# A convolution applied behind its projection, records loaded in two parts, and the last squared sums taken early

**Profile.** One profiled execution on the slowest core, in us unless ns is written; L12 is line 12 of the kernel. 1 busy time (PEld: TensorE's weight loads), 2 busy tenths in 40 slices (PEclk: granted clock), 3 DMA queues, 4 the chain that ended last, 5 costly groups with the idle time before them and its releaser, 6 DMA issues.

```text
span 324.8 us, 5619 instructions; the slowest of 8 cores (316.2 to 324.8 us)
## 1 busy us (share of the span) xinstructions
PE 285.7 (88%) x1855; PEld 183.0 (56%) x1855; DVE 210.7 (65%) x672; ACT 174.8 (54%) x349; POOL 153.0 (47%) x218
## 2 busy tenths in 40 slices
PE   5499999999999676858696999999998999999994
PEld 4344334344444454545464668889643565577883
DVE  0359999999879379799999043201558877864200
ACT  1137667669745864654453554623666666553421
POOL 1229487878947748669897630000005344351000
PEclk9679999999999989899999899999999999999999
DMA  3890333414569734448986004800000000000000
GB/s 107 223 336 13 129 132 151 171 69 166 226 187 271 221 99 125 147 119 240 302 244 234 0 2 92 293 0 2 1 0 0 2 0 2 0 4 0 2 0 16
DMA packets 27247, 35.16 MB, mean 108 GB/s; under 512 B 2385, under 2 KB 22353, under 8 KB 25681
## 3 DMA queue, kind: packets, MB, share of 16 engines
q1 hardware_dynamic: 26930, 34.26, 33.2%
q10 hardware_dynamic: 288, 0.54, 0.4%
HBM read 26.20 MB, written 8.60 MB: 107 GB/s over the span
## 4 chain that ended last, share of the span: by engine, by line
PE 59%; POOL 13%; issue 10%; DVE 7%; DMA 6%; ACT 3%; SPq 0%; POOLq 0%; DVEq 0%; ACTq 0%
PE banks L1232 13%; PE banks L239 12%; POOL det L1061 4%; PE banks L1434 4%; PE banks L1206 3%; PE banks L1418 3%; DMA x<-in_x 3%; POOL wide L1062 2%; PE banks L401 2%; PE banks L457 2%; DMA ring<-psi 2%; PE banks L465 2%; POOL early L1062 2%; PE banks L1408 2%; POOL early L1042 2%
## 5 line engine op out<-in xcount | busy, mean ns | idle before, releaser
L239 PE MATMUL banks<-wide,valueT 128*128 128x512 f32 x128 | 58.4, 599 | 0.2 <-ACT u L535 0.2
L1717 POOL TENSOR_SCALAR pr<-pr,rs,sg 128x512 f32<-128x512 f32 (+1 forms) x32 | 20.9, 663 | 72.3 <-DVE rs L1625 72.3
L239 PEld LDWEIGHTS banks<-wide,valueT 128*128 128x128 f32 x128 | 23.7, 190 | 33.2 <-issue 32.1
L951 DVE TENSOR_TENSOR det<-banks,ring 128x1024 f32<-128x1024 f32 x32 | 37.9, 1214 | 2.2 <-DMA ring<-psi 2.2
L380 DVE SCALAR_TENSOR_TENSOR banks<-ring,beta,banks 128x64 f32<-128x64 f32 x128 | 35.6, 278 | 0.0
L617 POOL TENSOR_TENSOR spare<-spare 128x512 f32<-128x512 f32 (+3 forms) x40 | 27.5, 688 | 13.6 <-ACT spare L264 11.2
L1061 POOL TENSOR_TENSOR det<-det 128x256 f32<-128x256 f32 x32 | 23.4, 732 | 19.9 <-DVE det L951 19.9
L833 ACT COPY early<-banks 128x512 f32<-128x512 f32 x32 | 18.9, 591 | 24.2 <-PE banks L714 24.2
L377 DVE TENSOR_TENSOR banks<-banks,bc 128x64 f32<-128x64 f32 x128 | 29.1, 227 | 2.0 <-DVE ring L383 0.8
L711 PE MATMUL banks<-ident,det 128*128 128x128 f32 x64 | 14.0, 302 | 18.6 <-POOL det L1061 7.7
L1232 PE MATMUL banks<-bc 128*128 128x256 f32 x128 | 28.6, 380 | 0.0
(11 more groups left out here) (225 smaller groups left out, 578.6 us busy)
## 6 DMA issues: line engine op xcount, KB each, us to landing
ring<-psi SPq DMA_DIRECT2D x15, 768.0 KB, 8.1
psi<-ring SPq DMA_DIRECT2D x7, 1024.0 KB, 3.9
wide<-in_w_bc SPq DMA_DIRECT2D x4, 1024.0 KB, 11.2
bc<-in_f_h SPq DMA_DIRECT2D x2, 1024.0 KB, 10.5
wide<-in_f_h SPq DMA_DIRECT2D x2, 1024.0 KB, 7.3
bc<-in_wkv SPq DMA_DIRECT2D x1, 1024.0 KB, 10.2
ring<-psi SPq DMA_DIRECT2D x2, 384.0 KB, 6.8
bc<-in_f_w SPq DMA_DIRECT2D x3, 256.0 KB, 6.5
```

Source lines behind the costliest of these rows:

```text
L239: mm = pe.matmul(k.bank[4 + g % 2 * 2 + u][:], m["valueT"][:, c, t * P:(t + 1) * P], w_bc[:, c, o:o + 4 * HN], start=(c == 0), stop=(c == 1))
L951: dve.tensor_tensor(pp[:, q % 2].rearrange("p (i b k c n) -> p i b k c n", b=2, k=2, c=2, n=N), sc.unsqueeze(4).broadcast_to([P, G4, 2, 2, ...
L1717: pool.tensor_scalar(row, row, rs[:, g % 2, sl, h:h + 1], sg[:, sl, hd:hd + 1], ALU.mult, ALU.mult).then_inc(s["scaled"], 1)
```

**Old kernel.**

| | us |
|---|---|
| time, median of 3 runs (322.4 to 323.56) | 323.27 |
| the profiled execution | 326.47 |
| its span, slowest core (cores 316.2 to 324.8) | 324.8 |
| busy: PE, DVE, ACT, POOL | 285.7, 210.7, 174.8, 153.0 |
| granted TensorE clock from 6.6 to 11.4 us, 11.4 to 18.7 us, 18.7 to 21.3 us, 21.3 us on | 0.87, 0.50, 0.67, 1.00 |
| DVE products `det<-banks,ring`, mean of one, and of the scale ahead of it | 1.214, 0.682 |
| DVE busy in 102 to 112, 112 to 122, 122 to 132, 132 to 142, 142 to 152 us | 6.16, 6.28, 9.01, 8.37, 9.93 |

**Computes.**

```python
proj = einsum('btd,od->bto', x, W_in)          # gate 256, value 256, 2 parameters per head
conv = dw_bias + sum(xp[:, k:k + T] * dw_weight[:, k] for k in range(4))   # xp: value, padded by 3
value = silu(conv)
dt = clip(softplus(params[..., 0] + dt_bias), 1e-4, 0.1)
kd = 0.5 * sigmoid(params[..., 1]);  A = exp(A_log)
bc = einsum('bti,oi->bto', value, W_bc).reshape(B, T, H, 4, N)
bc = bc / (sqrt(sum(bc * bc, -1, keepdims=True)) + 1e-8)
# a step of the recurrence, H = 32 heads, N = 32 states, u = value
S = 1 / (1 + dt*k + dt*dt*A)
z = S * (z - dt*A*s + dt*(Bz*u));  s = s + dt*z + dt*(Bx*u)
y = Cz.z + Cx.s
y = (y + skip * value) * silu(gate);  out = y @ W_out.T
```

**Patch.** The convolution is applied behind the projection: TensorE projects the raw value once for each half, ScalarE multiplies by the last tap, and VectorE adds the other three with shifted multiply-adds. The tap weights are loaded as 128 x 2 x 4 numbers and no longer broadcast to 128 partitions; the small loads move from SyncE's queue to ScalarE's, behind which x and W_in stand first. TensorE runs 12 warm-up matmuls (each 128 x 128) instead of 9. The first two pairs' records are loaded in two parts: 112 tokens once seven blocks are stored, the last 16 tokens at the end; the last block is stored in two pieces and not three. The squares of pairs 12 to 14 are made in `front`, that of pair 15 at the first step of the mix; the sums of the last four pairs stand behind units 1, 3, 5 and 8 and not 6, 8, 12 and 14, the first late sum stands ahead of the first divide, and the second divide moves behind unit 4.

```diff
-LAST_PIECES = ((0, STEPS // 2), (STEPS // 2, STEPS // 4), (3 * STEPS // 4, STEPS // 4))
+LAST_PIECES = ((0, STEPS // 2), (STEPS // 2, STEPS // 2))
+SOONER = P - STEPS
+RL = 4
...
+FIRST_WARM = 12
...
-def windows(psi, t, first, lanes):
+def windows(psi, t, first, lanes, token=0, tokens=P):
 
     steps = P + 1
-    return bass.AP(tensor=psi.tensor, offset=(t * H + first) * steps * REC + 2 * N,
-                   ap=[[REC, P], [steps * REC, lanes], [1, WIN]])
+    return bass.AP(tensor=psi.tensor, offset=((t * H + first) * steps + token) * REC + 2 * N,
+                   ap=[[REC, tokens], [steps * REC, lanes], [1, WIN]])
+
+
+def slot_of(n):
+
+    return (n + RL - 1) % RL
+
+
+def load_tokens(sp, rec, psi, n, token, tokens, sem):
+
+    t, f = divmod(2 * n, HG)
+    sp.dma_start(rec[token:token + tokens, slot_of(n)], windows(psi, t, G4 * f, 2 * G4, token, tokens)).then_inc(sem, 16)
...
-    xn, dwb, wk, pick = cut(TILES, D), cut(DI, KC), cut(KC, DI), cut(LINKS, 2, P)
+    xn, conv, other, pick = cut(TILES, D), cut(2, T), cut(2 * T), cut(LINKS, 2, P)
...
-        sp.dma_start(alog[0:H, :], ins["A_log"]).then_inc(s["alog_loaded"], 16)
-        for t in range(TILES):
-            sp.dma_start(A[t * H:(t + 1) * H], ins["A_log"]).then_inc(s["A_loaded"], 16)
-        sp.dma_start(db[:], ins["db"]).then_inc(s["conv_loaded"], 16)
...
-            if i == NBLK - 2:
+            if i == NBLK - 3:
...
+            if i == NBLK - 2:
+
+                for r in range(RINGX):
+                    sp.wait_ge(stored[r], 16 * len(range(r, NBLK - 1, RINGX)))
+                for n in range(2):
+                    load_tokens(sp, rec_ring(m), scratch["psi"], n, 0, SOONER, loaded[slot_of(n)])
+        sp.wait_ge(stored[(NBLK - 1) % RINGX], 16 * (len(range((NBLK - 1) % RINGX, NBLK, RINGX)) + len(LAST_PIECES) - 1))
...
-        def tap_weights(tap):
-            dve.tensor_tensor(wk[:, tap], w_in[:, DI + PCOL:], dwb[:, :, tap], ALU.mult).then_inc(s["wk"], 1)
+        def add_tap(c, tap):
+
+            back = KC - 1 - tap
+            dve.wait_ge(s["tap"], 4 * c + back)
+            dve.scalar_tensor_tensor(out=conv[:, c, back:], in0=CONV[c][:, 0:T - back], scalar=dw[:, c, tap:tap + 1],
+                                     in1=conv[:, c, back:], op0=ALU.mult, op1=ALU.add).then_inc(s["tap"], 1)
 
         dve.wait_ge(s["dtb_loaded"], 16)
         dve.wait_ge(s["dk_ready"], 1)
         raw = DK[:, 0:TILES * PCOL].rearrange("p (t c) -> p t c", c=PCOL)[:, :, 0:H]
         dve.tensor_tensor(dt[:].rearrange("p (t h) -> p t h", h=H), raw,
                           dtb[:].unsqueeze(1).broadcast_to([P, TILES, H]), ALU.add).then_inc(s["biased"], 1)
...
-        dve.wait_ge(s["w_loaded"], 16)
-        dve.wait_ge(s["conv_loaded"], 32)
-        tap_weights(0)
         dve.wait_ge(s["exp2"], 2)
         dve.tensor_scalar(e2[:], e2[:], BIG, None, ALU.min).then_inc(s["capped"], 1)
-        tap_weights(1)
+        add_tap(0, 2)
         dve.wait_ge(s["ln2"], 2)
         dve.tensor_scalar(dt[:], e2[:, 0], DT_MIN, DT_MAX, ALU.max, ALU.min).then_inc(s["dt"], 1)
         dve.wait_ge(s["dt"], 1)
         dve.wait_ge(s["kd"], 1)
         dve.scalar_tensor_tensor(out=fm[:], in0=kd[:], scalar=K_MAX, in1=dt[:], op0=ALU.mult,
                                  op1=ALU.mult).then_inc(s["fm"], 1)
-        for tap in range(2, KC):
-            tap_weights(tap)
+        add_tap(0, 1)
+        add_tap(0, 0)
         dve.memset(low(-1)[:, 0], 0.0).then_inc(s["init"], 1)
         dve.memset(low(-1)[:, 1], 1.0).then_inc(s["init"], 1)
         for n in range(2):
             dve.wait_ge(s["exF"], n + 1)
             dve.tensor_tensor(ab[:, n], dt[:], ex[:, n], ALU.mult).then_inc(s["ab"], 1)
+        for tap in (2, 1, 0):
+            add_tap(1, tap)
         dve.reciprocal(rdt[:], dt[:]).then_inc(s["rdt"], 1)
...
-        def convolve(c, taps):
-            for tap in taps:
-                pe.wait_ge(s["wk"], tap + 1)
-                mm = pe.matmul(CONV[c][:], wk[:, tap, c * P:(c + 1) * P], xp[:, tap:tap + T], start=(tap == 0),
-                               stop=(tap == KC - 1))
-            if tap == KC - 1:
-                mm.then_inc(s["conv"], 1)
+        def project_value(c):
+            pe.matmul(CONV[c][:], w_in[:, DI + PCOL + c * P:DI + PCOL + (c + 1) * P], xp[:]).then_inc(s["raw"], 1)
 
         def project_gate(c):
-            pe.matmul(GATE[c][:], w_in[:, c * P:(c + 1) * P], xp[:, PAD:]).then_inc(s["gate_ready"], 1)
+            pe.matmul(GATE[c][:], w_in[:, c * P:(c + 1) * P], xp[:]).then_inc(s["gate_ready"], 1)
...
-        for _ in range(WARM):
+        for _ in range(FIRST_WARM):
...
         for c in range(2):
+            project_value(c)
+        for c in range(2):
             project_gate(c)
-        convolve(0, range(KC - 2))
 
         pe.wait_ge(s["lf"], 1)
         pe.matmul(CUM[:, 0:P], ones_lt[:], lf[:]).then_inc(s["LF"], 1)
         pe.matmul(CUM[:, P:2 * P], ones_le[:], lf[:]).then_inc(s["LF"], 1)
...
-        convolve(0, range(KC - 2, KC - 1))
...
-        convolve(0, range(KC - 1, KC))
-        convolve(1, range(KC))
...
-        act.dma_start(dwb[:], ins["dw"].unsqueeze(0).broadcast_to([P, DI, KC])).then_inc(s["conv_loaded"], 16)
+        act.dma_start(alog[0:H, :], ins["A_log"]).then_inc(s["alog_loaded"], 16)
+        act.dma_start(dw[:], ins["dw"].rearrange("(c p) k -> p c k", p=P)).then_inc(s["conv_loaded"], 16)
+        act.dma_start(db[:], ins["db"]).then_inc(s["conv_loaded"], 16)
+        for t in range(TILES):
+            act.dma_start(A[t * H:(t + 1) * H], ins["A_log"]).then_inc(s["A_loaded"], 16)
         act.preload_act_table_set("natural_log_exp_and_others")
...
+        act.wait_ge(s["conv_loaded"], 32)
+        act.wait_ge(s["raw"], 1)
+        act.mul(conv[:, 0], CONV[0][:], dw[:, 0, KC - 1:KC]).then_inc(s["tap"], 1)
         act.wait_ge(s["capped"], 1)
...
         act.activation(lf[:], fm[:], ACT.Ln, bias=1.0).then_inc(s["lf"], 1)
+        act.wait_ge(s["raw"], 2)
+        act.wait_ge(s["tap"], 4)
+        act.mul(conv[:, 1], CONV[1][:], dw[:, 1, KC - 1:KC]).then_inc(s["tap"], 1)
         act.wait_ge(s["LF"], 2)
...
-        act.wait_ge(s["conv_loaded"], 32)
         for c in range(2):
-            act.wait_ge(s["conv"], c + 1)
-            act.activation(m["valueT"][:, c], CONV[c][:], ACT.Silu, bias=db[:, c:c + 1]).then_inc(s["value"], 1)
+            act.wait_ge(s["tap"], 4 * (c + 1))
+            act.activation(m["valueT"][:, c], conv[:, c], ACT.Silu, bias=db[:, c:c + 1]).then_inc(s["value"], 1)
...
+            if g == 2 * TILES + 2:
+                store_low(act, g + 5)
             keep(act, g)
-            if 2 * TILES <= g < 2 * TILES + 3:
+            if 2 * TILES <= g < 2 * TILES + 2:
                 store_low(act, g + 5)
-            if g < WEIGHED:
-                square(act, g)
+            square(act, g)
...
+            if n < 2:
+                load_tokens(sp, rec, scratch["psi"], n, SOONER, P - SOONER, loaded[slot_of(n)])
             else:
-                load_rec(sp, rec, scratch["psi"], 2 * n, 2, n % RL, loaded[n % RL])
+                load_tokens(sp, rec, scratch["psi"], n, 0, P, loaded[slot_of(n)])
...
-            if p in (1, 2, 4, 5):
-                fr["square"](act, WEIGHED + p - 1 - p // 4)
+            if p == 0:
+                fr["square"](act, PAIRS - 1)
...
         dve.wait_ge(fs["factors"], 4)
+        sums(SUMMED)
         divide(0)
         scale(0)
         scale(1)
-        sums(SUMMED)
         sums(SUMMED + 1)
-        divide(1)
         done = 0
         for q in range(UNITS):
             products(q)
                     state(t, f)
                 evacuate(t, f)
                 done += 1
-            if q in (6, 8, 12, 14):
-                sums(WEIGHED + q // 2 - 3 - q // 12)
-            if q in (9, 19):
-                divide(2 + q // 19)
+            if q in (1, 3, 5, 8):
+                sums(WEIGHED + q // 2 - q // 8)
+            if q in (4, 9, 19):
+                divide(1 + q // 9)
```

More of the change, by code:

```diff
@@ L134, in two_by_two @@
     return bass.AP(tensor=v.tensor, offset=v.offset, ap=[list(v.ap[0]), [WIN, G4], [2 * N, 2], [2 * N, 2], [N, 2], [1, N]])
[L137 to L141, removed]
 def divisors(dve, m, rn, t, done, before):
@@ L153, in front @@
 def front(k, m, ins, scratch, sb, sem, block):
-    PAD = KC - 1
     PCOL = 2 * H
@@ L165, in front @@
     db = sb("db", P, 2)
+    dw = sb("dw", P, 2, KC)
     skip = sb("skip", P, 2)
@@ L181, in front @@
     pfT = cut(T)[0:PCOL]
-    xp = cut(T + PAD)
+    xp = cut(T)
     w_in = cut(2 * DI + PCOL)
@@ L193, in front @@
     alphaA = m["bc"][:, HG * LINKS:].rearrange("p u (t n) -> p (u t) n", n=N)
-    sq = (dwb.rearrange("p o t -> p (o t)"), wk.rearrange("p t o -> p (t o)"))
+    sq = (conv.rearrange("p c t -> p (c t)"), other)
     half = xn.rearrange("p t (a n) -> p (t a) n", n=N // 2)
@@ L200, in front @@
         "mv", "vare", "std", "rstd", "xn", "xnT_ready", "xnT_taken", "dk_ready", "biased", "exp2", "capped", "ln2",
```

(41 more changed lines are left out.)

**Effect.** Slower: a run takes 1.7% more time than it did.

The changed kernel took 329.84 us (median of 4 runs, 326.23 to 333.49) beside 322.98 us for the kernel before (4 runs, 322.40 to 323.56). The ratio is 1.017, 95% interval 1.012 to 1.022: slower. Ratios leave out disturbed runs, in which the cores of one die ran longer at a lower clock; the times are medians of all runs. Two further comparisons gave 1.0117 (1.0045 to 1.0189) and 1.0123 (1.0066 to 1.0181). The profiled execution of the changed kernel took 326.23 us; its cores span 316.6 to 324.5 us, and core 1 is the slowest. That profiled execution is no longer than the one of before (326.47 us), so the whole spans don't tell the difference; the stages do.

What follows compares the result with a forecast made beforehand. Three stretches were taken to carry the sum: the mix's beginning, the first record load behind the last store, and the front. 323.3 - 5.5 - 1 - 1 = 315.8 us, range 311 to 321.

Steps and rivals of the forecast that it cites:

- The mix: Mix's beginning: VectorE's 10.0 us idle over four reduces waiting for squares goes; 5 to 6 us gained.
- The records: First record load behind the last store: early loads leave 16 of 128 tokens for the end; 1 us gained.
- The front: Before the recurrence and projections: earlier x, clock staying up, no ScalarE wait for the convolution, against three taps; 1 us gained.
- can come earlier: Front: x, no longer beside a 512 KB broadcast, can be loaded earlier; no separate size given.
- the clock stay up: Front, TensorE: with longer warm-up and earlier x, four 512-column products take 3.4 us, not 6.9.
- The warm-up: Front, TensorE: twelve warm-up matmuls end about 1.4 us later than nine.
- The taps ahead of the recurrence: VectorE, between last dt product and reciprocal: three taps, about 0.65 us each; recurrence 1.8 us later if the clock stays low.
- The projections: After the front: start at least 1.6 us earlier, as ScalarE's 1.65 us wait for the convolution goes.
- The strongest way to the other side: Counter-case, 326 us: low clock and taps delay recurrence 1.8 us, early loads hold last store 3 us, loop gains 2 us.

**Why the prediction was wrong.**

The forecast was 315.8 us, 7.5 us faster; the kernel became about 1.2 to 1.7% slower. The main cause of the measured outcome is the place of the small loads. The change moves the five loads of A_log from SyncE's queue to ScalarE's; SyncE then issues W_bc's 4 MB at 2.3 us instead of 5.2 to 9.0 us (over the cores), and the 4 KB loads of A share the DMA engines with it. They took 10.5 us from issue to landing and not 4.5 us (slowest core). ScalarE's exp of A stands in program order ahead of the dt chain, the instructions that make the time step dt for the recurrence. So the first exp of that chain, whose input was written at 14.6 us, started at 19.1 us, where before it had not waited, and the recurrence of 128 steps started at 28.1 us and not at 21.3 us (medians of the cores). Of these 6.8 us about 4.6 are the wait for A; the other 2.2 lie behind that exp, in the stretch that took in the convolution's taps. With the small loads alone put back on SyncE's queue the kernel took 321.55 us beside 327.98 us on the same chip, 6.4 us less; on another chip the same step, both times without the early record loads, was 328.36 to 323.44 us, 4.9 us. With the loads left on ScalarE's queue and W_bc held until they had landed, A landed in 3.8 us and the ratio to the kernel before was 0.998, where the changed kernel had 1.012 on the same chip.

The Trainium skill ("DMA: Bandwidth & Descriptors", section "Issuing engines are not separate DMA queues") says that DMAs started by different engines run on the same 16 DMA engines and interleave. The traces agree: the second queue gave A no path of its own, as its loads took 10.5 us beside W_bc and 3.8 us on the same queue without it. The same page ("Queues, rings and completion order") says that each DMA engine goes round the queues that have work for it packet by packet; by that rule alone a few small packets would lose little, and the 10.5 us measured are what decides here.

Step by step:

- **The mix, said to gain 5 to 6 us because VectorE's waits for four squares go: right, and right in size.** With only the squares and sums moved, the kernel before went from 323.63 to 318.34 us, 5.3 us (ratio 0.981 on each of two chips). The waits for squares fell from 10.0 to 0.2 us in the changed kernel, and about half of that reached the end, as forecast.
- **The records, said to gain 1 us: not seen.** It was foreseen that the last stores, now twice as large, would queue behind the early loads, but priced too low: they took 11.1 us to land and not 2.8 us, and the first product came 14.3 us after the recurrence's end and not 10.1 us. Yet with the records loaded as before the kernel took 323.44 us, beside 322.20 us with early loads: no difference that the intervals show. The first product came 3.6 us apart in these two kernels and the last product equally long after the recurrence (91.6 and 91.4 us): the first product did not set the end of the mix.
- **The front, said to gain 1 us: wrong, and here the prediction failed.** The move of the small loads was read only as a help to x ("can come earlier"); that it also brought W_bc forward, by 6.7 us on the slowest core, onto loads for which ScalarE waits, was left out of the sum: a term put at nothing that measured 6.4 us. And x did not come earlier: 8.0 us in both. With the loads back it came at 6.9 us, beside 7.8 us in the changed kernel on that chip. Nor did the clock stay up: on the slowest core TensorE was granted 0.53 of full speed from 9 to 14 us and 0.50 from 14 to 18 us, in spite of 12 warm-up matmuls. From 12 to 15 us all eight cores of the changed kernel were at 0.50, and three of eight before were at 1.00. The warm-up, said to end 1.4 us later, ended 0.8 us later (7.4 and 6.6 us, medians). And the first of the scans' matmuls had begun at 21.3 us before, not at 21.5, which changes nothing. With the loads back, on the two cores where x came at 5.4 and 5.7 us, the clock did stay at 1.00 from 6 to 15 us, and the recurrence began 14.2 us after x, where the median is 16.1 us. But an early x alone was not enough: with the loads and the records both put back, a core with x at 5.7 us was at 0.50 from 12 to 15 us.
- **The taps ahead of the recurrence, priced at three times 0.65 us and in all at 1.8 us if the clock stays low: somewhat low, and not the only cost.** They measured 0.75 us each (2.31 us for three with what lies between them). With the small loads back the recurrence started 16.1 us after x's first use, and 13.5 us before (medians): 2.6 us later, through the taps, ScalarE's two multiplies and its waits of 1.00 and 1.19 us. The projections, said to start 1.6 us earlier at least, started 5.2 us later (28.8 us with the loads back, 28.5 before). The lead was there only relative to the recurrence (5.6 us after its start and not 7.1) and was spent again: they ran 73 us and not 71.
- **The strongest way to the other side, 326 us:** it named the low clock, the taps and the late stores. Together with whatever the same parts gained, these are the 3.2 us between the kernel with the loads back and the one with the sums alone, and not the 6.4 us that turned the result. The kernel came out at 328 to 330 us for a reason that this way did not hold.

On one chip the steps are: 323.63 us before, 318.34 with the sums alone, 321.55 with the convolution, the warm-up and the records added, 327.98 with the small loads moved as well. The three steps add up to the whole because each is the difference of two of these times; that is no check of them. How the 3.2 us divide between the convolution and the records on that chip was not measured.

**What to carry to other kernels.**

When a load moves to another queue, ask what now goes out earlier in its old place, and which engine waits in program order for anything that shares the DMA engines with it: here four loads of 4 KB held the recurrence, beside 4 MB that nobody read before the projections at 31 us or later. A big load that isn't needed yet can go out behind the small ones: here the small loads ahead of it on the same queue gave 6.4 us back, and one wait ahead of it brought the ratio from 1.012 to 0.998. To put the exp of A behind those of the dt chain would be another way, and was not tried. A change of several parts should be priced part by part, since the part that gained 5.3 us was worth keeping alone.

**What the runs showed that I had not expected.**

With matmuls taken off TensorE, the ones that stayed ran slower. Before, the convolution's matmuls filled the stretch ahead of the projections. In the changed kernel TensorE is busy for 2.85 of 7.00 us there, and the projections begin at half clock. They ran 71.0 us on every core of the kernel before and of the one with the sums alone, and 72.3 to 73.8 us on every core of the changed kernel and of the one with the small loads back. No run kept TensorE busy there in the changed kernel, so that the idle stretch is the cause is read from the rows and not shown by an experiment. TensorE's stretches on the slowest core before (core 7): busy us of PE, PEld, DVE, ACT and POOL with their instruction counts, then granted clock, DMA share and GB/s.

```profile
24.00:31.00 7.00, 6.56 (x24) 3.06 (x22) 7.00 (x47) 5.34 (x9) 7.00 (x8) 1.00 0.10 27
31.00:73.00 42.00, 41.85 (x91) 16.13 (x92) 40.98 (x266) 29.32 (x42) 29.58 (x48) 1.00 0.31 126
```

and of the changed kernel (core 1):

```profile
24.00:31.00 7.00, 2.85 (x12) 1.54 (x12) 6.03 (x22) 5.48 (x13) 4.14 (x5) 0.67 0.00 0
31.00:73.00 42.00, 41.72 (x88) 16.48 (x88) 40.73 (x266) 27.88 (x41) 28.25 (x46) 0.89 0.31 126
35.00:39.00 4.00, 4.00 (x5) 1.84 (x6) 4.00 (x27) 2.43 (x3) 2.66 (x11) 0.50 0.14 57
```

The chip matters as much as this change: the same kernel before took 329.12 us on one and 323.56 us on another. On the slower one the kernel with the sums alone was granted 0.83 of full clock (core 5) from 73 to 102 us, with TensorE busy throughout, and 1.00 on the faster one; over all eight cores it was 0.83 to 0.89 on the one and 1.00 on the other.
